# Second mix layer of a two-layer graph network: value products in units between the spreads, out products between the attention batches

## The chip, the cores and the metric

The kernel runs on one NeuronCore of a Trainium2 chip. The metric is device time in microseconds (us) of one launch; lower is better. The time before is 1348.62 us, the median of three runs (1344.18 to 1350.04).

## The reference

1250 nodes with 512 features and 20000 edges pass two layers. A layer adds a graph convolution and a "mix" (attention) of the normalised rows to the rows, and then an expert stage. The change lies in the mix of the second layer, from its value products on, and in the normalisation that follows it. With B = 1, S = 1250 tokens, H = 8 heads of 64 features:

```python
qkv = x @ W_qkv.T + b_qkv                       # x: (1, 1250, 512)
q, k, v = split(qkv.reshape(B, S, H, 3 * D))    # per head
q = sigmoid(q)
k = sigmoid(k)
i = sum(q * sum(k, 1), 3)
o = sum(k * sum(q, 1), 3)
i_hat = sum(q * sum(k / o, 1), 3)
o_hat = sum(k * sum(q / i, 1), 3)
vw = v * softmax(o_hat, 1)
kv = einsum('bshd,bshe->bsde', k, vw)
r = einsum('bshd,bsde->bshe', q / i, kv) * sigmoid(i_hat)
out = r.reshape(B, S, E) @ W_out.T + b_out
...
x = x + gnn(xn) + out
x = x + ffn(layernorm(x))
```

The sums over axis 1 run over all tokens. In the last product each token's eight heads attend to each other; no token sees another there. The kernel takes ten tokens (a group, 80 rows) in one matmul and masks what belongs to different tokens.

## The kernel before

Everything is written by hand: each engine has its own list of instructions, and semaphores order them across engines. A `nc.Block()` ends with all engines in step. PSUM is `bank`, eight banks of 512 columns. `xn_c` holds the normalised rows with features on partitions (four blocks `b` of 128). The stage has two blocks of its own.

The first block (before: L1295 to L1464) goes as follows on PE. Eight head products (L1307) give q and k of one head each, 1250 columns in five pieces of 250, in the three banks 0 to 2 or 3 to 5 by turns; ScalarE takes the sigmoid and its sums (L1370). `values_of(m)` (L1317) makes v for two heads in the same three banks, with weights in the upper third of `wqkv1`, which lies in the room of `qi`; VectorE adds the bias and lays v into `kv` (L1398). A small product with `swap` (L1338, L1355) moves the sums of q under k and back. `token_sums` (L1324) multiply all eight heads of qk with 16 columns of sums, in three chunks of 500, 500 and 250 tokens; VectorE inverts them (L1412), ScalarE takes the high part (L1374), VectorE the low part (L1417). `spread_rows(h)` (L1332) spreads the two parts of 16 rows over 128 partitions for head h: six matmuls. VectorE weights q and k with them and sums (L1432). Then the swap and the token sums come once more, maxima and softmax (L1439 to L1457), and a second round of eight spreads, behind each of which VectorE writes a pair of products (L1461, L1462) into `qi` and `kv`.

The second block (L1467 to L1565) has 25 batches of five groups. `scores(n)` (L1484, and turns of v, L1487) needs the masks of batch n-2 to be taken; VectorE masks the scores (L1542, into `pm_sb`, which lies in the room of `xn_c`) and copies the turned v (L1544); `values(n)` (L1497) needs both; ScalarE copies the result into `r_c` (L1560, L1561). Only when all 25 are copied do the ten out products run (L1512, 125 tokens each, banks 6 and 7 by turns). VectorE adds each to `x_res` (L1549) and takes its statistics (L152, L154); after five tiles come variance, root (ScalarE, L163), `norm_rstd` and the normalised rows (L179, five kept in `norm_rows`); PE turns them (`norm_turn`, L191, two banks) and ScalarE copies them into `xn_c` (`norm_columns`, L197).

The last block (from L1586) needs the whole of `xn_c` for a mean, picks one expert, and ends with its products.

Of the kernel before, what the change touches and what calls it, by code (L numbers as in the profile page):

```python
# [24 lines left out]
P = 128  # L25
# [54 lines left out]
def build(nc, t):  # L80
    with ExitStack() as top:
# [1005 lines left out]
        with ExitStack() as layer1:  # L1087
            qi = sb("qi", [P, H * N], scope=layer1)
            qi_h = qi[:].rearrange("p (h n) -> p h n", h=H)
            wqkv1 = qi[:, 0:KB * 3 * D].rearrange("p (b n) -> p b n", b=KB)  # L1090
# [11 lines left out]
            with ExitStack() as scope:  # L1102
# [17 lines left out]
                with nc.Block() as block:  # L1120
# [85 lines left out]
                    def _(sp):  # L1206
# [6 lines left out]
                        sp.dma_start(wqkv1, blocks(t["L1_mix_W_qkv"])).then_inc(s_w1l, 16)  # L1213
# [42 lines left out]
            with ExitStack() as scope:  # L1256
# [3 lines left out]
                free = xn_c[:].rearrange("p b n -> p (b n)")  # L1260
                pm_sb = free[:, 0:2 * BATCH * GW].rearrange("p (q n) -> p q n", q=2)
# [36 lines left out]
                with nc.Block() as block:  # L1298
                    @block.tensor
                    def _(pe):  # L1300
                        pe.wait_ge(s_w1l, 48)
                        for h in range(H):
                            if h >= 2:
                                pe.wait_ge(s_qkc, h - 1)
                            for c in range(NC5):
                                for b in range(KB):
                                    ins = nc.tensor.matmul(banks3(h % 2)[:, c, 0:CW], wqkv1[:, b, h * P:(h + 1) * P],  # L1307
                                                           xn_c[:, b, c * CW:(c + 1) * CW], start=b == 0, stop=b == KB - 1)
                            ins.then_inc(s_qk, 1)
                        def values_of(m):  # L1310
                            if m < 2:
                                pe.wait_ge(s_qkc, H - 1 + m)
                            else:
                                pe.wait_ge(s_vcp, 2 * m - 2)
                            for c in range(NC5):
                                for b in range(KB):
                                    ins = nc.tensor.matmul(banks3(m % 2)[:, c, 0:CW], wqkv1[:, b, 2 * D + m * P:2 * D + (m + 1) * P],  # L1317
                                                           xn_c[:, b, c * CW:(c + 1) * CW], start=b == 0, stop=b == KB - 1)
                            ins.then_inc(s_v, 1)
# [15 lines left out]
                        values_of(0)  # L1335
                        pe.wait_ge(s_qkc, H)
                        pe.wait_ge(s_swap, 1)
                        nc.tensor.matmul(bank[:, 6, 0:H], swap[:], sums[:], start=True, stop=True).then_inc(s_sw, 1)  # L1338
                        values_of(1)
                        values_of(2)  # L1340
                        pe.wait_ge(s_lh, 1)
                        token_sums(0, 6)
                        token_sums(1, 7)
                        values_of(3)
                        pe.wait_ge(s_inv, 1)
                        token_sums(2, 6)
                        pe.wait_ge(s_lo, NC)
                        for h in range(H):
                            if h < 2:
                                pe.wait_ge(s_vcp, 2 * KB - 2 + 2 * h)  # L1350
                            else:
# [3 lines left out]
                        nc.tensor.matmul(bank[:, 6, 0:H], swap[:], sums2[:], start=True, stop=True).then_inc(s_sw, 1)  # L1355
                        pe.wait_ge(s_lh, 2)
                        pe.wait_ge(s_ioc, H)
                        for c in range(NC):
                            token_sums(c, c)
                        pe.wait_ge(s_lo, 2 * NC)  # L1360
                        for h in range(H):
                            if h >= 2:
                                pe.wait_ge(s_kt, h - 1)
                            spread_rows(h).then_inc(s_hat, 1)

                    @block.scalar
                    def _(act):
                        for h in range(H):
                            act.wait_ge(s_qk, h + 1)
                            nc.scalar.activation(by5(qk[:, h, 0:N]), head_chunks(h % 2), ACT.Sigmoid, bias=bias_c[:, h:h + 1],  # L1370
                                                 accum_out=sums[:, h:h + 1]).then_inc(s_qkc, 1)
                        for c, (a, w) in enumerate(CHUNKS):
                            act.wait_ge(s_inv, c + 1)
                            nc.scalar.copy(row_hi[:, a:a + w], inv[:, a:a + w]).then_inc(s_hi, 1)  # L1374
                        for c, (a, w) in enumerate(CHUNKS):
# [3 lines left out]
                        for c, (a, w) in enumerate(CHUNKS):  # L1379
                            nc.scalar.activation(ex_hat[:, a:a + w], bank[0:H2, c, 0:w], ACT.Exp, bias=nmax[:],  # L1380
                                                 accum_out=sm3[:, c:c + 1]).then_inc(s_ex, 1)
                        for c, (a, w) in enumerate(CHUNKS):
                            act.wait_ge(s_fac, c + 1)
                            nc.scalar.copy(row_hi[:, a:a + w], sig_hat[:, a:a + w]).then_inc(s_hi, 1)

                    @block.vector
                    def _(dve):
# [6 lines left out]
                        def v_bias(m):  # L1394
                            dve.wait_ge(s_v, m + 1)
                            for c in range(2):
                                rows = slice(c * HD, (c + 1) * HD)
                                V.tensor_scalar(kv[HD:P, :, 2 * m + c].rearrange("p (c g) s -> p c g s", c=NC5),  # L1398
                                                head_chunks(m % 2)[rows].rearrange("p c (g s) -> p c g s", s=GROUP),
                                                bias_c[rows, H + m:H + m + 1], None, ALU.add).then_inc(s_vcp, 1)  # L1400

                        def place_sums(n):
                            dve.wait_ge(s_sw, n)
                            chain(V.tensor_copy(sw[:], bank[:, 6, 0:H]))
# [14 lines left out]
                        v_bias(0)  # L1419
                        place_sums(1)  # L1420
                        v_bias(1)
                        v_bias(2)
                        inverse(0, 6)
                        inverse(1, 7)
                        low(0)
                        low(1)
                        v_bias(3)
                        inverse(2, 6)
# [38 lines left out]
                with nc.Block() as block:  # L1467
                    NB = GROUPS // BATCH

                    norm_rows = adj[0:TP, 0:HALF * D].rearrange("p (t d) -> p t d", t=HALF)  # L1470
# [5 lines left out]
                    def _(pe):  # L1476
# [24 lines left out]
                        for n in range(NB):  # L1501
                            scores(n)
                            if n >= 1:
                                values(n - 1)
                        values(NB - 1)
                        pe.wait_ge(s_rc, NB)

                        def out_product(i):
                            if i >= 2:
                                pe.wait_ge(s_oc, i - 1)  # L1510
                            for b in range(KB):
                                ins = nc.tensor.matmul(bank[0:TP, 6 + i % 2, :], r_c[:, b, i * TP:(i + 1) * TP], w_out[:, b],  # L1512
# [3 lines left out]
                        for i in range(HALF + 2):  # L1516
                            out_product(i)
                        turned = 0
                        for i in range(HALF + 2, NT):
                            for _ in range(2):  # L1520
                                if turned < HALF:
                                    norm_turn(pe, 3, turned, norm_rows)
                                    turned += 1
                            out_product(i)
                        for i in range(turned, NT):
# [10 lines left out]
                    def _(dve):  # L1536
                        mask4 = tokmask[0:GW, 0:GW].unsqueeze(1).to_broadcast([GW, BATCH, GW])
                        for n in range(NB):
                            dve.wait_ge(s_pm, n + 1)
# [5 lines left out]
                        chain = Chain(dve, dve_n)  # L1545
                        for c in range(2):
                            for i in range(c * HALF, (c + 1) * HALF):
                                dve.wait_ge(s_o, i + 1)
                                nc.vector.tensor_tensor(x_res[:, i], x_res[:, i], bank[0:TP, 6 + i % 2, :], ALU.add).then_inc(s_oc, 1)  # L1549
                                dve.wait_ge(s_oc, i + 1)  # L1550
                                ins = norm_stats(dve, 3, i)
                            chain(ins)
                            norm_variance(c)
                            norm_apply(dve, chain, 3, c, norm_rows)

                    @block.scalar
                    def _(act):
# [4 lines left out]
                        for c in range(2):  # L1562
                            norm_root(act, 3, c)
                            for i in range(c * HALF, (c + 1) * HALF):
                                norm_columns(act, 3, i, xn_c)  # L1565
# [152 lines left out]
```

## Time and profile before

| | |
|---|---|
| median of three runs | 1348.62 us (1344.18 to 1350.04) |
| the profiled execution's own time | 1351.04 us |
| its span, first to last instruction | 1349.2 us |
| mean granted TensorE clock | 0.888 of full speed |
| PE busy | 1115.8 us (83%) |
| PE weight loads busy | 802.9 us (60%) |
| VectorE (DVE) busy | 591.0 us (44%) |
| ScalarE (ACT) busy | 251.0 us (19%) |
| GpSimd (POOL) busy | 171.9 us (13%) |

Shares are averages over stages with different limits. PE means the matmuls, PEld the weight loads that run beside them. The clock is a share of full speed: 1.00 is 2.4 GHz and 0.50 is 1.2 GHz; a value between them over a stretch says that both levels were granted in it. A busy PE is one that has a matmul under way, at whichever clock.

### The profile page before, as it was taken

The numbers are of one execution on the slowest core, as the hardware profiler recorded it, in microseconds if no ns is written. First come the engines' busy times: TensorE is split into PE (matmuls) and PEld (weight loads), VectorE is DVE, ScalarE is ACT, GpSimd is POOL, SyncE is SP. The second block draws the span as 40 slices with busy tenths as digits, with TensorE's granted clock in tenths as the row PEclk, the third lists the DMA queues.
The fourth block names the chain that finished last, engine by engine and source line by source line (L and its number), as shares of the span: only waits on it lengthen the run. The fifth ranks groups of instructions, "written<-read, shape, count | busy, mean of one in ns | idle before, by whom it ended". The sixth has DMA issues, their size and how long they took to land. (4 is left out here: it accounts for less than half of the span.)

```text
span 1349.2 us, 15848 instructions
## 1 busy us (share of the span) xinstructions
PE 1115.8 (83%) x5373; PEld 802.9 (60%) x5373; DVE 591.0 (44%) x1478; ACT 251.0 (19%) x542; POOL 171.9 (13%) x155
## 2 busy tenths in 40 slices
PE   0299999999999109999999995478999987899928
PEld 0155458744443109899889894236788662688426
DVE  3498761144443304453545462735300463632564
ACT  0042221111000013423223331030011001022030
POOL 0001013000000350511133141500000000000000
PEclk9999999999998659999999997689999967555959
DMA  8300003000000563450541443430000000000012
GB/s 300 142 1 2 1 2 141 1 0 0 0 0 0 181 175 109 164 179 31 180 164 56 155 179 107 126 139 2 1 0 1 0 0 0 0 1 1 0 40 76
DMA packets 40625, 89.79 MB, mean 67 GB/s; under 512 B 10316, under 2 KB 11397, under 8 KB 40559
## 3 DMA queue, kind: packets, MB, share of 16 engines
q1 hardware_dynamic: 23330, 49.31, 10.4%
q0 software_dynamic: 15968, 37.05, 8.5%
q10 hardware_dynamic: 1260, 2.56, 0.6%
q8 instruction: 40, 0.66, 0.2%
q14 instruction: 27, 0.21, 0.1%
HBM read 65.46 MB, written 23.41 MB: 66 GB/s over the span
## 5 line engine op out<-in xcount | busy, mean ns | idle before, releaser
L1025 PEld LDWEIGHTS bank<-slot_c,w_sb 128*128 128x128 f32 x1536 | 177.5, 194 | 3.0 <-DVE slot_c L1064 1.2
L1025 PE MATMUL bank<-slot_c,w_sb 128*128 128x128 f32 x1536 | 177.8, 277 | 0.8 <-DVE slot_c L1064 0.8
L1055 ACT ACTIVATE hid<-bank,b_sb 128x128 f32<-128x128 f32 x192 | 70.5, 367 | 204.2 <-PE bank L1025 204.1
L969 POOL TENSOR_TENSOR w_lo<-w_sb,w_hi 128x512 fp32r<-128x512 f32 x64 | 80.0, 1282 | 220.8 <-ACT w_hi L1043 220.8
L1074 DVE CAST hid_hi<-hid 128x128 fp32r<-128x128 f32 x192 | 62.1, 323 | 54.9 <-ACT hid L1055 54.9
L494 PE MATMUL bank<-hot_pair,hot_src 125*125 125x500 bf16 x175 | 49.1, 404 | 37.8 <-DVE hot_pair L436 37.1
L1034 PE MATMUL bank<-w_hi,hid_hi 128*128 128x512 f32 x192 | 77.2, 402 | 0.0
L1034 PE MATMUL bank<-w_lo,hid_hi 128*128 128x512 f32 x192 | 75.1, 391 | 0.0
L1034 PE MATMUL bank<-w_hi,hid_lo 128*128 128x512 f32 x192 | 74.8, 389 | 0.0
L240 PE MATMUL bank<-w_kv,xn_c 128*125 128x512 f32 x160 | 73.0, 599 | 0.0
L1307 PE MATMUL bank<-xn_c,qi 128*128 128x250 f32 x320 | 69.4, 380 | 2.8 <-PEq L1217 2.8
L1307 PEld LDWEIGHTS bank<-xn_c,qi 128*128 128x128 f32 x320 | 61.6, 193 | 10.7 <-issue 3.2
L1076 DVE TENSOR_TENSOR hid_lo<-hid,hid_hi 128x128 fp32r<-128x128 f32 x192 | 63.9, 333 | 6.6
L1082 DVE TENSOR_TENSOR y_sb<-bank,b_sb 128x512 f32<-128x512 f32 x24 | 16.6, 692 | 105.8 <-PE bank L1034 105.8
L1007 PE MATMUL bank<-ident,slot_r 128*128 128x128 f32 x100 | 15.9, 283 | 55.9 <-DMA slot_r<-slots_x 55.9
L494 PEld LDWEIGHTS bank<-hot_pair,hot_src 125*125 125x125 bf16 x175 | 24.3, 142 | 60.7 <-DVE hot_pair L436 48.1
L436 DVE TENSOR_SCALAR hot_pair<-iota,pair 125x500 bf16<-125x500 f16 x175 | 59.5, 340 | 0.0
L935 POOL DMA_INDIRECT slots_x<-rows,place_i x20 | 24.0, 1198 | 231.6 <-DVE place_i L920 225.8
L1398 DVE TENSOR_SCALAR adj<-bank,bias_c 64x1250 f32<-64x1250 f32 x8 | 12.2, 1519 | 92.0 <-PE bank L1317 91.8
L435 DVE TENSOR_SCALAR hot_src<-iota,src_lo 125x125 bf16<-125x125 f16 x175 | 46.2, 264 | 13.3 <-PE bank L494 7.8
L240 PEld LDWEIGHTS bank<-w_kv,xn_c 128*125 128x125 f32 x160 | 28.4, 187 | 29.8 <-issue 29.0
L1007 PEld LDWEIGHTS bank<-ident,slot_r 128*128 128x128 f32 x100 | 11.7, 145 | 57.4 <-DMA slot_r<-slots_x 57.4
(302 smaller groups left out, 1934.8 us busy)
## 6 DMA issues: line engine op xcount, KB each, us to landing
w_sb<-in_L_ffn_w POOLq DMA_DIRECT2D x12, 2048.0 KB, 11.1
w_sb<-in_L_ffn_w SPq DMA_DIRECT2D x4, 2048.0 KB, 10.4
slots_x<-zeros SPq DMA_DIRECT2D x14, 512.0 KB, 11.0
slot_r<-slots_x SPq DMA_DIRECT2D x25, 256.0 KB, 2.8
slots_y<-y_sb SPq DMA_DIRECT2D x24, 256.0 KB, 2.0
qi<-in_L_mix_W_qkv SPq DMA_DIRECT2D x1, 3072.0 KB, 11.9
x_res<-in_x ACTq DMA_DIRECT2D x2, 1250.0 KB
out_x<-x_res SPq DMA_DIRECT2D x10, 250.0 KB
```

The costliest lines, as they stand in the source:

```text
L240: ins = nc.tensor.matmul(out, xn_c[:, b, i * TP:(i + 1) * TP], w_kv[:, b, g * D:(g + 1) * D], start=b == 0, stop=b == KB - 1)
L435: V.tensor_scalar(hot_src[:, k], iota[0:TP, 0:TP], src_lo[:, bass.ds(first + k, 1)], None, ALU.is_equal)
L436: V.tensor_scalar(hot_pair[:, k], iota[0:TP, :], 512.0 * w, pair[:, bass.ds(first + k, 1)], ALU.add, ALU.is_equal).then_inc(s_hot, 1)
L494: nc.tensor.matmul(bank[0:TP, w % 2, 0:WC], hot_src[:, k], hot_pair[:, k], start=k == 0, stop=False, skip_group_check=True).then_inc(s_use ...
L969: nc.gpsimd.tensor_tensor(w2_lo[:, e % 2, f], w2_sb[:, e % 2, f], w2_hi[:, e % 2, f].bitcast(F32), ALU.subtract).then_inc(s_wlo, 1)
L1007: ins = nc.tensor.transpose(turn_p[:, b], slot_r[:, b * P:(b + 1) * P], ident[:])
L1025: ins = nc.tensor.matmul(hid_p[:, f % 4], w1_sb[:, q, b, f * P:(f + 1) * P], slot_c[:, b], start=b == 0, stop=b == KB - 1)
L1034: ins = nc.tensor.matmul(y_p, left[:, f], right[:, q, f], start=f == 0 and k == 0, stop=f == FB - 1 and k == 2)
L1055: nc.scalar.activation(hid[:, f], hid_p[:, f % 4], ACT.Gelu, bias=b1_sb[:, q, f:f + 1]).then_inc(s_gelu, 1)
L1074: nc.vector.tensor_copy(hid_hi[:, f], hid[:, f]).then_inc(s_hhi, 1)
L1076: nc.vector.tensor_tensor(hid_lo[:, f], hid[:, f], hid_hi[:, f].bitcast(F32), ALU.subtract).then_inc(s_hlo, 1)
L1307: ins = nc.tensor.matmul(banks3(h % 2)[:, c, 0:CW], wqkv1[:, b, h * P:(h + 1) * P], xn_c[:, b, c * CW:(c + 1) * CW], start=b == 0, stop=b ...
```

## The change

Value products: the four `values_of(m)` of 1250 columns become twenty `value_unit(u)` of 250 columns in banks 6 and 7 by turns. Five run ahead of the first spreads, three between them, one behind the second swap, four behind the second token sums, seven between the second spreads. Their weights get a load and a place of their own (in the adjacency's room, `w_v1`), and the bias is added by ScalarE (`v_bias(u)`, two pieces of 64 partitions a unit), not by VectorE.

Second block: out product i runs as soon as the batches that hold its 125 tokens are copied (`ready[i]` is 3, 5, 8, 10, 13, 15, 18, 20, 23, 25), between the scores of batch n+1 and the values of batch n, in bank 6 alone. VectorE adds and takes statistics (`out_tile`) ahead of the next batch's mask. From tile 5 on it also writes one normalised row tile per out product; two turns run between the batches and eight behind the last, in bank 7 alone. `pm_sb` moves to the room of `qk` and `norm_rows` keeps four tiles, not five.

```diff
 def turn_bank(which, i):
-    return (7, 2)[i % 2] if which == 0 else (6 if which == 1 else 0) + i % 2
+    return (7, 2)[i % 2] if which == 0 else 7 if which == 3 else (6 if which == 1 else 0) + i % 2
...
-    if i >= 2:
-        pe.wait_ge(s_evac, base + i - 1)
+    behind = 1 if which == 3 else 2
+    if i >= behind:
+        pe.wait_ge(s_evac, base + i - behind + 1)
...
-sp.dma_start(wqkv1, blocks(t["L1_mix_W_qkv"])).then_inc(s_w1l, 16)
+sp.dma_start(wqk1, blocks(t["L1_mix_W_qkv"])[:, :, 0:2 * D]).then_inc(s_w1l, 16)
...
+sp.dma_start(w_v1, blocks(t["L1_mix_W_qkv"])[:, :, 2 * D:3 * D]).then_inc(s_w1v, 16)
...
+def value_unit(u):
+    m, c = u // NC5, u % NC5
+    if u == 0:
+        pe.wait_ge(s_w1v, 16)
+    if u >= 2:
+        pe.wait_ge(s_vcp, u - 1)
+    for b in range(KB):
+        ins = nc.tensor.matmul(bank[:, 6 + u % 2, 0:CW], w_v1[:, b, m * P:(m + 1) * P],
+                               xn_c[:, b, c * CW:(c + 1) * CW], start=b == 0, stop=b == KB - 1)
+    ins.then_inc(s_v, 1)
...
 for h in range(H):
...
     spread_rows(h).then_inc(s_io, 1)
+    if h in (1, 3, 5):
+        value_unit(5 + h // 2)
...
+value_unit(8)
 pe.wait_ge(s_lh, 2)
-pe.wait_ge(s_ioc, H)
 for c in range(NC):
     token_sums(c, c)
+for u in range(9, 13):
+    value_unit(u)
 pe.wait_ge(s_lo, 2 * NC)
 for h in range(H):
...
     spread_rows(h).then_inc(s_hat, 1)
+    if h >= 1:
+        value_unit(12 + h)
...
+def v_bias(u):
...
+    for k in range(2):
+        rows = slice(k * HD, (k + 1) * HD)
+        ins = nc.scalar.activation(kv[HD:P, c * GROUPS // NC5:(c + 1) * GROUPS // NC5, 2 * m + k],
+                                   bank[rows, 6 + u % 2, 0:CW].rearrange("p (g s) -> p g s", s=GROUP),
+                                   ACT.Identity, bias=bias_c[rows, H + m:H + m + 1])
+    ins.then_inc(s_vcp, 1)
...
+scores(0)
+for n in range(NB):
+    if n + 1 < NB:
+        scores(n + 1)
+    for i in tiles_after(n):
+        out_product(i)
+        if i >= HALF + 2:
+            norm_turn(pe, 3, i - HALF - 2, norm_rows)
+    values(n)
+for i in tiles_after(NB):
+    out_product(i)
+for i in range(2, NT):
+    norm_turn(pe, 3, i, norm_rows)
...
+def out_tile(i):
+    dve.wait_ge(s_o, i + 1)
+    nc.vector.tensor_tensor(x_res[:, i], x_res[:, i], bank[0:TP, 6, :], ALU.add).then_inc(s_oc, 1)
...
+for n in range(NB):
+    for i in tiles_after(n - 1):
+        out_tile(i)
     dve.wait_ge(s_pm, n + 1)
```

How this moves instructions, at three places. First PE, from the head products to the first spread; before, with L1307 the head products, L1317 the value products, L1338 the swap, L1324 the token sums and L1332 the spread:

```order
L1307 MATMUL bank<-xn_c,qi 128x250 x160
L1317 MATMUL bank<-xn_c,qi 128x250 x20
L1338 MATMUL bank<-sums,swap 128x8
L1317 MATMUL bank<-xn_c,qi 128x250 x40
L1324 MATMUL bank<-qk,sw 16x500 x16
L1317 MATMUL bank<-xn_c,qi 128x250 x20
L1324 MATMUL bank<-qk,sw 16x250 x8
L1332 MATMUL bank<-row_hi,select 128x2x250
```

All 80 matmuls of the value products stand ahead of the first spread. The same place in the change:

```order
L1313 MATMUL bank<-xn_c,qi 128x250 x160
L1323 MATMUL bank<-xn_c,adj 128x250 x8
L1345 MATMUL bank<-sums,swap 128x8
L1323 MATMUL bank<-xn_c,adj 128x250 x4
L1330 MATMUL bank<-qk,sw 16x500 x16
L1330 MATMUL bank<-qk,sw 16x250 x8
L1323 MATMUL bank<-xn_c,adj 128x250 x8
L1338 MATMUL bank<-row_hi,select 128x2x250
```

20 of the 80 (five units of four) are left there, and the three chunks of token sums follow each other.

Second PE again, at the end of the batches before (L1484 and L1487 scores and turned v of the last batch, L1497 the values of two batches, L1512 the out products, L191 the turns):

```order
L1484 MATMUL bank<-qi,adj 80x80
L1487 MATMUL bank<-ident,adj 80x64
L1497 MATMUL bank<-xn_c,vg_sb 64x80 x10
L1512 MATMUL bank<-w_out,r_c 125x512 x28
L191 MATMUL bank<-ident,adj 128x125 x8
L1512 MATMUL bank<-w_out,r_c 125x512 x4
```

Seven out products of four matmuls stand in a row behind the last values. In the change, at the first of them (L1506 and L1509 scores and turned v, L1528 an out product, L1519 values):

```order
L1506 MATMUL bank<-qi,adj 80x80
L1509 MATMUL bank<-ident,adj 80x64
L1528 MATMUL bank<-w_out,r_c 125x512 x4
L1519 MATMUL bank<-qk,vg_sb 64x80 x5
L1506 MATMUL bank<-qi,adj 80x80
L1509 MATMUL bank<-ident,adj 80x64
```

One out product stands between the scores of a batch and the values of the batch ahead of it.

Third VectorE, behind the last batches before (L1542 mask, L1544 copy, L1549 addition, L152 and L154 statistics):

```order
L1542 TENSOR_TENSOR xn_c<-bank,tokmask 80x400
L1544 COPY vg_sb<-bank 80x320
L1549 TENSOR_TENSOR x_res<-x_res,bank 125x512
L152 BN_STATS stats<-x_res 125x6
L154 BN_AGGR moments<-stats 125x2
L1549 TENSOR_TENSOR x_res<-x_res,bank 125x512
```

and in the change at the first out product (L1576 mask, L1578 copy, L1560 addition):

```order
L1576 TENSOR_TENSOR qk<-bank,tokmask 80x400
L1578 COPY vg_sb<-bank 80x320
L1560 TENSOR_TENSOR x_res<-x_res,bank 125x512
L152 BN_STATS stats<-x_res 125x6
L154 BN_AGGR moments<-stats 125x2
L1576 TENSOR_TENSOR qk<-bank,tokmask 80x400
L1578 COPY vg_sb<-bank 80x320
```

The addition and the statistics of a tile now stand ahead of a batch's mask and copy.

## Rows read from the trace of the kernel before

**Rows 1.** Stage table: stretch, its us, busy us of each engine (instructions), PEclk, DMA.

```profile
1038.50:1092.70 54.20, 51.52 (x213) 34.81 (x211) 22.47 (x16) 3.01 (x5) 0.00 (x0) 1.00 0.00 1
1092.70:1111.40 18.70, 17.09 (x48) 13.92 (x48) 11.72 (x16) 0.00 (x0) 0.00 (x0) 0.50 0.00 0
1111.40:1131.40 20.00, 19.52 (x50) 5.25 (x50) 1.68 (x4) 1.15 (x2) 0.00 (x0) 0.87 0.00 1
1131.40:1139.40 8.00, 0.01 (x1) 0.02 (x1) 5.61 (x15) 5.02 (x11) 0.00 (x0) 0.63 0.00 0
1139.40:1166.00 26.60, 19.23 (x48) 14.34 (x49) 23.28 (x16) 0.00 (x0) 0.00 (x0) 0.50 0.00 0
1166.00:1243.20 77.20, 76.47 (x625) 68.86 (x625) 24.20 (x50) 15.93 (x51) 0.00 (x0) 0.50 0.01 1
1243.20:1290.60 47.40, 42.94 (x120) 21.19 (x120) 22.23 (x52) 7.26 (x13) 0.00 (x0) 0.90 0.00 0
1290.60:1349.20 58.60, 32.22 (x128) 25.57 (x128) 30.52 (x43) 8.32 (x9) 0.00 (x0) 0.76 0.22 67
```

**Rows 2.** Order of time, value products to inverse rows: start us, us, engine, line.

```profile
1047.24 16.75 PEld L1317 LDWEIGHTS bank<-xn_c,qi 128*128 128x128 f32 x80
...
1064.32 13.59 PE L1324 MATMUL bank<-qk,sw 128*16 128x500 f32 x32
...
1081.24 1.31 DVE L1417 TENSOR_TENSOR row_lo<-ex_hat,row_hi 16x500 fp32r<-16x500 f32 x2
...
1086.46 3.55 PE L1324 MATMUL bank<-qk,sw 128*16 128x250 f32 x16
...
1090.05 1.71 DVE L1412 RECIPROCAL ex_hat<-bank 16x250 f32<-16x250 f32 x1 [0.41 <-PE bank L1324]
```

**Rows 3.** Order of time, first spreads: first matmul of two spreads, one weighting.

```profile
1094.94 0.62 PE L1332 MATMUL bank<-row_hi,select 16*128 16x500 f32 x1
...
1097.04 0.62 PE L1332 MATMUL bank<-row_hi,select 16*128 16x500 f32 x1
...
1097.27 1.46 DVE L1432 CUSTOM_DVE_ANT_1 qi<-qk,bank 128x1250 f32<-128x1250 f32 x1 [0.63 <-PE bank L1332]
```

**Rows 4.** Order of time on VectorE, two of the 25 attention batches.

```profile
1172.06 0.57 DVE L1542 TENSOR_TENSOR xn_c<-bank,tokmask 80x400 f32<-80x400 f32 x1 [2.10 <-PE bank L1487]
1172.55 0.48 DVE L1544 COPY vg_sb<-bank 80x320 f32<-80x320 f32 x1
1175.13 0.57 DVE L1542 TENSOR_TENSOR xn_c<-bank,tokmask 80x400 f32<-80x400 f32 x1 [2.11 <-PE bank L1487]
```

**Rows 5.** Order of time on VectorE, PE and ScalarE: out products and normalisation.

```profile
1251.83 0.69 DVE L1549 TENSOR_TENSOR x_res<-x_res,bank 125x512 f32<-125x512 f32 x1 [1.80 <-PE bank L1512]
...
1253.28 0.18 DVE L154 BATCH_NORM_AGGREGATE moments<-stats 125x2 f32<-125x6 f32 x1
...
1273.94 3.60 PE L1512 MATMUL bank<-w_out,r_c 128*125 128x512 f32 x8
1277.38 0.59 PE L191 MATMUL bank<-ident,adj 125*128 125x125 f32 x4
...
1285.18 4.75 PE L191 MATMUL bank<-ident,adj 125*128 125x125 f32 x20 [3.77 <-DVE adj L179]
...
1286.32 0.58 ACT L197 COPY xn_c<-bank 128x500 f32<-128x500 f32 x1 [2.79 <-PE bank L191]
```

**Rows 6.** Single line L1560, copies of a batch's result: duration ns min/median/max.

```profile
L1560 ACT COPY r_c<-bank x25: 318/319/320, 1170.5 to 1242.5; 64x200 f32<-64x200 f32 x25
```

**Rows 7.** Order of time on VectorE, second spreads: first and last of eight pairs.

```profile
1141.87 1.45 DVE L1461 TENSOR_TENSOR qi<-qi,bank 64x1250 f32<-64x1250 f32 x1 [2.54 <-PE bank L1332]
...
1164.02 1.46 DVE L1462 TENSOR_TENSOR adj<-bank,qk 64x1250 f32<-64x1250 f32 x1
```

**Rows 8.** Stage table, columns as in rows 1: the first us of the out products.

```profile
1243.00:1247.00 4.00, 3.78 (x6) 1.73 (x7) 0.00 (x0) 1.45 (x2) 0.00 (x0) 0.61 0.00 0
```

**Rows 9.** DMA issues: tensors, queue, count, KB each, us to landing.

```profile
qi<-in_L_mix_W_qkv SPq DMA_DIRECT2D x1, 3072.0 KB, 11.9
```

More of the change, by code:

```diff
@@ L1298, in build, with _ @@
                 with nc.Block() as block:
+                    @block.sync
+                    def _(sp):
+                        sp.dma_start(w_v1, blocks(t["L1_mix_W_qkv"])[:, :, 2 * D:3 * D]).then_inc(s_w1v, 16)
                     @block.tensor
@@ L1381, in _ @@
                                                  accum_out=sm3[:, c:c + 1]).then_inc(s_ex, 1)
+                        for u in range(9, 11):
+                            v_bias(u)
                         for c, (a, w) in enumerate(CHUNKS):
@@ L1384, in _ @@
                             nc.scalar.copy(row_hi[:, a:a + w], sig_hat[:, a:a + w]).then_inc(s_hi, 1)
+                        for u in range(11, 4 * NC5):
+                            v_bias(u)
                     @block.vector
@@ L1392, in _ @@
                         V.tensor_copy(swap[:, HD:P], ident[:, 0:HD]).then_inc(s_swap, 1)
[L1394 to L1400, printed above, removed]
                         def place_sums(n):
                             dve.wait_ge(s_sw, n)
-                            chain(V.tensor_copy(sw[:], bank[:, 6, 0:H]))
+                            chain(V.tensor_copy(sw[:], bank[:, 5, 0:H]))
                             V.tensor_tensor(sw2[:].rearrange("p (h k) -> p h k", k=H2 + 2)[:, :, 0:2],
@@ L1418, in low @@
                                             ALU.subtract).then_inc(s_lo, 1)
-                        v_bias(0)
                         place_sums(1)
[L1421 to L1424, printed above, removed]
+                        inverse(0, 0)
+                        inverse(1, 1)
                         low(0)
                         low(1)
-                        v_bias(3)
-                        inverse(2, 6)
+                        inverse(2, 2)
                         low(2)
@@ L1468, in build, with tiles_after @@
                     NB = GROUPS // BATCH
-                    norm_rows = adj[0:TP, 0:HALF * D].rearrange("p (t d) -> p t d", t=HALF)
+                    norm_rows = adj[0:TP, H * N:H * N + 4 * D].rearrange("p (t d) -> p t d", t=4)
+                    ready = [-(-(i + 1) * TP // (BATCH * GROUP)) for i in range(NT)]
+                    def tiles_after(n):
+                        return [i for i in range(NT) if ready[i] == n]
                     def score_bank(q):
@@ L1544, in _ @@
                             nc.vector.tensor_copy(vg_sb[0:GW, n % 2], bank[0:GW, 2 + n % 2, 0:BATCH * HD]).then_inc(s_vgc, 1)
[L1545 to L1554, printed above, removed]
+                        for i in tiles_after(NB - 1) + tiles_after(NB):
+                            out_tile(i)
+                        norm_rstd(dve, chain, 3, 1)
+                        for i in range(HALF, NT):
+                            norm_row(dve, 3, i, norm_rows)
                     @block.scalar
@@ L1561, in _ @@
                             nc.scalar.copy(r_out(n, 1), r_in(n, 1)).then_inc(s_rc, 1)
[L1562 to L1565, printed above, removed]
+                            for i in tiles_after(n):
+                                if i == HALF:
+                                    norm_root(act, 3, 0)
+                                if i >= HALF + 2:
+                                    norm_columns(act, 3, i - HALF - 2, xn_c)
+                        norm_root(act, 3, 1)
+                        for i in range(2, NT):
+                            norm_columns(act, 3, i, xn_c)
             with ExitStack() as scope:
```

81 lines of the change are left out of this document (37 added, 44 removed).

## The prediction, made before the changed kernel ran

> **What bounds the kernel now.** I read the stage table first (busy time of each engine and granted clock, stretch by stretch), then the order of time of each stage, then single lines. The last part of the page's chain lies in the final stage, which the diff leaves alone, so the stage table carries the argument. [rows 1] cut the program from the end of the query and key products (1038.5 us) to its end (1349.2) into eight stretches. The reader is to see three things. PE is the bound in most of them: 51.52 of 54.20 us, 17.09 of 18.70, 19.52 of 20.00, 76.47 of 77.20. PE does nothing in the 8.00 us of the softmax, and waits for VectorE in 1139.4 to 1166.0 (DVE 23.28 of 26.60). And the clock: in both stretches of spreads and in all attention batches PE got 0.50, its lower level (1.2 GHz), though it was busy almost throughout; in the value products and out products it got about 1.00 (2.4 GHz). Work that moves from a stretch at one level into a stretch at the other changes its price by two, so the clock decides most of the terms.
>
> **Prices.** 40 weight loads and matmuls make a value product of five units: 80 took 16.75 us [rows 2], so one unit of 250 columns (8 of them) costs 1.68 us at the high level and 3.35 at the low. Token sums cost 13.59 + 3.55 = 17.1 us [rows 2]. A spread starts 2.10 us after the one before it (1094.94 and 1097.04) at the low level, so 1.05 at the high; VectorE's weighting behind it takes 1.46 [rows 3]. An attention batch comes every 3.07 us at the low level [rows 4], half scores, half values. An out product takes 3.44 us (1273.94 to 1277.38) at the high level, 6.9 at the low [rows 5].
>
> **First spread.** Ahead of it PE now has 5 units instead of 20: 5 x 1.68 = 8.4, the swap 0.4, token sums 17.1: 25.9 us. The inverse rows of the last chunk follow: 2.6 us (reciprocal at 1090.05 [rows 2], first spread at 1092.7 [rows 1]) to 3.9 (two subtractions of together 1.31 [rows 2] now stand ahead of that reciprocal). I take 3.9, since the third token sums no longer stand behind a value product; two of the five units cover 3.4 of it. 26.4 against 54.2: **-27.8**. The cover is PE's own work, so nothing is exposed if it runs late. VectorE loses eight bias additions there; 40 ScalarE pieces take them over, at an estimated 0.40 us each (200 columns take 0.32 [rows 6]), 0.8 a unit, 16 us in all on an engine that is busy 3.01 of 54.20 us.
>
> **First spreads.** If the clock stays high as in the products ahead: 8 x 1.05 + 3 units 5.0 = 13.4, then 2.3 until VectorE has weighted the last head: 15.7 against 18.7, **-3.0**. At the low level it would be 28.5.
>
> **Second swap and token sums.** Before, 0.87 granted over 20.0 us is 5.2 us at the low level, which cost 2.6. Unit 8 is added (1.68) and hides the placing of the sums. PE still has only two spreads and a wait of 2 us ahead of the swap, so I keep the 2.6: 0.6 + 1.7 + 17.0 + 2.6 = 21.9, **+1.9**.
>
> **Softmax.** Units 9 and 10 run at once; 11 and 12 wait for ScalarE, which biases 9 and 10 (1.6 us) only behind the Exp pieces, ahead of the high rows that VectorE waits for. VectorE's own normalising covers most of that. 8.3 against 8.0: **+0.3**.
>
> **Second spreads.** VectorE's pairs bound it: eight from 1141.87 to 1165.48 [rows 7], 2.95 each. A spread and a unit cost PE 2.73 at the high level, 5.45 at the low. High: 1.05 + 0.1 + 23.6 + 0.5 to the next block = 25.3 against 26.6, **-1.3**. Seven units (11.8 us) vanish under VectorE.
>
> **Batches, out products, third normalisation.** Before 77.2 + 47.4 = 124.6 us. Now the batches start at the low level again (the last unit ends one pair, some 3 us, ahead of the block's end, and PE then has nothing to do; batches alone stayed at 0.50 for 77 us [rows 1]). Five scores and three values come before the first out product: 8 x 1.54 = 12.3 us. Out products raised the clock before: they began at 1243.2, and 0.61 over 1243 to 1247 [rows 8] puts the rise at 2.9 us behind their start. One costs 2.9 + 2.0 = 4.9 us when it begins low. The new wait is on VectorE: a batch's mask now stands behind the previous tile's addition and statistics, 1251.83 to 1253.46 [rows 5], and its own mask and copy take 1.0 [rows 4], so with some 0.2 at either end the values of that batch start 3.0 us behind the out product. PE has 1.5 us of other halves meanwhile at the high level, 3.07 at the low: the wait shows at the high level alone, 1.5 us per tile. A gap of two batches: 4.9 + 3.0 + 1.7 = 9.6, 10.0 with the normalised rows that five tiles add; one of three, whose end runs low again: 4.9 + 3.0 + 1.7 + 3.1 = 12.7, say 12.8. Five and four: 101.2. The end has its last out product 4.9, addition, statistics and root 2.3, then eight column copies of 0.58 [rows 5] with seven turns between, which one bank now keeps apart: 1.3 us a turn and copy at the high level (two), 1.7 at the low (five; a turn was 0.95 there, 4.75 for five [rows 5]). 4.9 + 2.3 + 0.6 + 2.6 + 8.5 = 18.9. Sum 12.3 + 101.2 + 18.9 = 132.4: **+7.8**. Bounds: 111.9 (high all through) and 143.1 (low between out products).
>
> **Covered.** The value weights, 1 MB, load behind the head products, 8 x 5 pieces of a unit's size, 67 us; 3 MB landed in 11.9 us [rows 9]. If that cover went, PE would wait up to 11.9. On SP the load stands alone in its block. The last 58.6 us stay.
>
> **Sum.** -27.8 - 3.0 + 1.9 + 0.3 - 1.3 + 7.8 = -22.1. The profiled execution took 1351.04 us, 0.2% above the median of 1348.62: **1328.9**, forecast 1329. About 0.5% (1341.9 to 1355.4) is what a measurement of this kernel can tell from no change.
>
> **Rivals.** *The batches keep the high level.* Once an out product has raised the clock, batches of half the length follow so closely that it holds. For: each gap now starts at the high level. Against: VectorE's wait leaves PE idle 1.5 us in each gap. Gaps of 8.1 and 9.8 us plus 2.5 for rows and root: 82.2, with start and end 111.9, -12.7 instead of +7.8: 1308.4. Chance 0.13.
>
> *The clock falls back behind every out product.* Then 4.9 + 2 or 3 x 3.07: 11.1 and 14.1 a gap, 143.1 in all, +18.5: 1339.6. For: 0.50 in 1166.0 to 1243.2, PE busy 76.47 of 77.20 [rows 1]. Against: each gap begins with half a batch at the high level. Chance 0.17. The Trainium skill (TensorE: Matmul & The Clock Gate, section A second HAM failure mode: psum-queue depth-cycling) speaks against the change in this way: cycling through PSUM banks with small idle times between groups of matmuls makes the clock swing, and throughput pays for each fall and rise. By that rule the sum would be this rival's; my forecast takes it for the long gaps alone. No run here shows yet which it is.
>
> *The spreads hold the clock low in spite of the units, and the kernel is slower.* Place: both stretches of spreads. For: 0.50 in both [rows 1]. Against: the units are the instructions of the value products, which got 1.00 over 54.20 us. Price: 28.5 instead of 15.7, and 8 x 2.1 + 7 x 3.35 + 1.5 = 41.8 instead of 25.3: +29.3, 1358. It decides once both stay low; one alone still leaves a gain. Chance 0.05.
>
> *Nothing is gained*, because a wait for ScalarE's pieces takes back what the units save: for that they would have to hold PE up by 22 us, and they last 16 in all. 1349, chance 0.03.
>
> **How the numbers follow.** Forecast 0.62 (its own range 1316 to 1338), rivals 0.13, 0.17, 0.05, 0.03. 1310 to 1340 leaves out the two last, half of the first rival and a little of the second, 0.2 together. Faster by over 0.5%: forecast and two rivals less 0.02, 0.90; the same 0.05; slower 0.05.
>
> **What would show it.** First spread some 26 us behind the last head product, against 54; clock near 1.00 through both stretches of spreads; seven units under VectorE's pairs of 2.95 us; in the batches a clock between 0.50 and 1.00 that rises at out products, gaps of about 10 and 13 us, and waits of the value matmuls for VectorE of about 1.5 us. From the first scores to the last column about 132 us: 112 means the first rival, 143 the second. Clock 0.50 in the spreads would make the forecast wrong.

## The result and the profile after

The changed kernel took **1328.65 us** (median of 4 runs, 1324.81 to 1329.00) against 1349.21 (4 runs, 1344.18 to 1350.04) for the kernel before beside it: ratio 0.9849, 95% interval 0.9818 to 0.9879. The profiled execution took 1328.49 us, span 1326.3 (before 1349.2), mean granted clock 0.917 (before 0.888).

The stage table of the changed kernel, columns as in [rows 1]: the first seven rows answer to its eight (batches and out products are one stretch now), the last five are pieces of those rows.

```profile
1038.40:1064.50 26.10, 25.86 (x91) 11.99 (x89) 10.12 (x8) 6.92 (x14) 0.00 (x0) 1.00 0.00 1
1064.50:1086.70 22.20, 20.38 (x72) 15.48 (x72) 11.45 (x16) 3.50 (x8) 0.00 (x0) 0.75 0.00 1
1086.70:1108.50 21.80, 21.75 (x58) 7.54 (x58) 1.68 (x4) 2.08 (x4) 0.00 (x0) 0.87 0.00 0
1108.50:1117.20 8.70, 7.24 (x34) 5.92 (x33) 5.69 (x15) 7.71 (x17) 0.00 (x0) 1.00 0.00 0
1117.20:1144.10 26.90, 25.35 (x105) 19.15 (x104) 23.28 (x16) 7.41 (x16) 0.00 (x0) 0.94 0.00 1
1144.10:1268.90 124.80, 103.09 (x745) 66.82 (x745) 44.95 (x102) 23.28 (x63) 0.00 (x0) 0.83 0.00 1
1268.90:1326.30 57.40, 31.31 (x128) 24.97 (x128) 30.53 (x43) 8.32 (x9) 0.00 (x0) 0.77 0.22 68
...
1144.10:1151.30 7.20, 6.70 (x105) 6.10 (x105) 3.78 (x8) 1.91 (x6) 0.00 (x0) 1.00 0.01 3
1071.30:1078.70 7.40, 7.40 (x21) 5.56 (x20) 3.29 (x6) 0.93 (x2) 0.00 (x0) 0.55 0.01 2
1151.30:1163.10 11.80, 10.87 (x70) 6.05 (x69) 3.34 (x8) 1.27 (x4) 0.00 (x0) 1.00 0.01 1
1163.10:1176.00 12.90, 11.97 (x84) 7.79 (x84) 4.24 (x9) 1.91 (x6) 0.00 (x0) 0.74 0.00 0
1176.00:1184.00 8.00, 7.07 (x59) 4.47 (x60) 3.31 (x7) 1.28 (x4) 0.00 (x0) 1.00 0.01 2
```

| stretch | before | predicted | after |
|---|---|---|---|
| to the first spread | 54.20 | 26.4 | 26.10 |
| first spreads | 18.70 | 15.7 | 22.20 |
| second swap, token sums | 20.00 | 21.9 | 21.80 |
| softmax | 8.00 | 8.3 | 8.70 |
| second spreads | 26.60 | 25.3 | 26.90 |
| batches, out products, normalisation | 124.6 | 132.4 | 124.80 |
| rest | 58.60 | 58.6 | 57.40 |

The total came out where it was forecast, but two terms missed, by +6.5 and by -7.6 us, and offset each other: that the sum fits is luck. The second spreads came out 1.6 us over and the rest 1.2 under. In the first spreads the clock fell: 0.55 over 1071.30 to 1078.70, with PE busy for 7.40 of those 7.40 us. The batches, which were to begin at the low level, began at 1.00: the first out product starts 7.2 us behind the first scores.

PE of the changed kernel in order of time (start, us, engine, line): the second spread, two value units, the first scores, the first out product and the values on both sides of it.

```profile
1065.76 0.38 PE L1338 MATMUL bank<-row_hi,select 16*128 16x500 f32 x1
...
1066.97 1.96 PE L1323 MATMUL bank<-xn_c,adj 128*128 128x250 f32 x8
1068.85 0.49 PE L1338 MATMUL bank<-row_hi,select 16*128 16x500 f32 x1
...
1078.77 3.65 PE L1323 MATMUL bank<-xn_c,adj 128*128 128x250 f32 x8
...
1144.16 0.27 PE L1506 MATMUL bank<-qi,adj 64*80 64x80 f32 x1 [1.61 <-PEq L1300]
...
1151.32 3.70 PE L1528 MATMUL bank<-w_out,r_c 128*125 128x512 f32 x8
1154.94 0.91 PE L1519 MATMUL bank<-qk,vg_sb 80*64 80x80 f32 x10
1157.65 0.88 PE L1519 MATMUL bank<-qk,vg_sb 80*64 80x80 f32 x10 [0.93 <-DVE qk L1576]
```

The same unit costs 1.96 us at one level and 3.65 at the other. Ahead of the first scores PE stood still for only 1.61 us. The second values behind the out product wait 0.93 us for VectorE, and VectorE's rows of that moment show why:

```profile
1155.05 0.69 DVE L1560 TENSOR_TENSOR x_res<-x_res,bank 125x512 f32<-125x512 f32 x1 [4.36 <-PE bank L1528]
1155.77 0.69 DVE L152 BATCH_NORM_STATS2 stats<-x_res 125x6 f32<-125x512 f32 x1
1156.50 0.18 DVE L154 BATCH_NORM_AGGREGATE moments<-stats 125x2 f32<-125x6 f32 x1
1156.60 0.55 DVE L1576 TENSOR_TENSOR qk<-bank,tokmask 80x400 f32<-80x400 f32 x1
1157.07 0.48 DVE L1578 COPY vg_sb<-bank 80x320 f32<-80x320 f32 x1
...
1163.06 0.69 DVE L1560 TENSOR_TENSOR x_res<-x_res,bank 125x512 f32<-125x512 f32 x1 [4.63 <-PE bank L1528]
```

VectorE idles 4.36 us until the out product ends, although the next batch's scores have long been there: the addition stands ahead of that mask in its queue. The mask comes at 1156.60, the copy ends at 1157.55, and the values start at 1157.65. The first gap (1155.05 to 1163.06) is 8.0 us at 1.00; in the next, 1163.10 to 1176.00, the clock is down to 0.74, and in the third it is back at 1.00. The nine gaps between the ten additions are 8.0, 13.0, 8.0, 9.7, 9.9, 17.1, 10.2, 13.4 and 10.1 us, together 99.4. PE's waits of this kind in the whole stretch (what waited, for what: us in total, times, longest):

```profile
PE bank L1519 <- DVE qk L1576: 12.9, 9, 3.9
```

There are nine, one in each gap: 0.93 us in each of the first four, up to 1.82 later, and 3.92 in the sixth, where VectorE also waits for ScalarE's root and writes the first normalised row tile.

### The profile page after: what moved, and what is told of

Its sections match the earlier page's. It is cut to its first block and busy times, and to the rows that moved or that the text cites. A ratio compares the mean times of both kernels' runs of the same rounds, so it can differ in the third digit from the quotient of the medians.

```text
span 1326.3 us, 15889 instructions
## 1 busy us (share of the span) xinstructions
PE 1092.1 (82%) x5373; PEld 771.7 (58%) x5373; DVE 577.0 (44%) x1470; ACT 269.3 (20%) x582; POOL 172.1 (13%) x155
## 5 line engine op out<-in xcount | busy, mean ns | idle before, releaser
L1075 DVE CAST hid_hi<-hid 128x128 fp32r<-128x128 f32 x192 | 61.9, 322 | 54.8 <-ACT hid L1056 54.7
L1083 DVE TENSOR_TENSOR y_sb<-bank,b_sb 128x512 f32<-128x512 f32 x24 | 16.6, 692 | 105.8 <-PE bank L1035 105.8
L1528 PE MATMUL bank<-w_out,r_c 128*125 128x512 f32 x80 | 47.8, 751 | 0.7 <-ACT r_c L1590 0.7
```

Of the source, the lines that this page charges most:

```text
L1075: nc.vector.tensor_copy(hid_hi[:, f], hid[:, f]).then_inc(s_hhi, 1)
L1528: ins = nc.tensor.matmul(bank[0:TP, 6, :], r_c[:, b, i * TP:(i + 1) * TP], w_out[:, b], start=b == 0, stop=b == KB - 1)
```

## The experiments

The kernel before took 1349.39 us (7 runs) beside the first four, 1350.41 (8) beside the next four and 1351.71 (9) beside the last; ratios are against those. "The first block" is everything up to the last spread, "the second" the attention batches to the last column.

### Units alone

The second block of the change is taken back, with its banks and rooms:

```diff
-scores(0)
 for n in range(NB):
-    if n + 1 < NB:
-        scores(n + 1)
-    for i in tiles_after(n):
-        out_product(i)
...
-    values(n)
+    scores(n)
+    if n >= 1:
+        values(n - 1)
+values(NB - 1)
...
+for i in range(HALF + 2):
+    out_product(i)
```

> The first block as changed (value units between the spreads), the second block as before (25 batches, then ten out products). Theory: the batches of the change began at the high level because the units kept PE at it up to the block's end, and a batch took 1.70 us there against 3.07 at 0.50; batches without out products have no wait for VectorE's additions, so they hold the high level to the end: some 25 x 1.70 = 43 us instead of 77.2, and the total is about 1294 us (1290 to 1303). Rival: batches alone fall to 0.50 whatever level they begin at; then the second block costs what it did before the change and the total is the time before less the first block's gain (26.1 + 22.2 + 21.8 + 8.7 + 26.9 = 105.7 against 127.5, so 21.8): 1327 us.

Measured: 1295.83 us, the median of 1293.89, 1294.68, 1296.98 and 1327.52. The ratio, 0.9597 (0.9572 to 0.9623), rests on the three that agree, whose median is 1294.68. Its stage table: batches, then out products and normalisation.

```profile
1142.10:1184.50 42.40, 41.68 (x615) 37.46 (x616) 24.12 (x50) 14.88 (x47) 0.00 (x0) 1.00 0.01 2
1184.50:1233.70 49.20, 44.05 (x130) 21.97 (x130) 22.22 (x52) 8.32 (x17) 0.00 (x0) 0.90 0.00 0
```

The 25 batches take 42.40 us at 1.00, and before took 77.20 at 0.50 [rows 1]; no line of theirs differs. So the theory holds in this trace: begun at the high level, the batches stay there. The run of 1327.52 us had a mean clock of 0.903 instead of 0.93; that is the time the rival gives, but no trace of it exists, so whether its batches fell to 0.50 stays open.

### Out products alone

The first block of the change is taken back instead:

```diff
-for u in range(2):
-    value_unit(u)
+values_of(0)
...
-value_unit(2)
+values_of(1)
+values_of(2)
...
-    if h in (1, 3, 5):
-        value_unit(5 + h // 2)
...
-    if h >= 1:
-        value_unit(12 + h)
```

> The first block as before, the second block as changed (out products and first normalised rows between the batches). Theory: the batches begin at 0.50 here, as the prediction had assumed for the whole change, so this block shows the prediction's +7.8 us (12.3 us to the first out product, gaps of about 10 and 13 us): about 1357 us. Rival: the second block costs what it costs in the changed kernel whatever it begins with, 124.8 against 124.6 us: 1349 us. A second rival: the interleaving alone gains, and would show as under 1345 us.

Measured: 1357.83 us (1354.30 to 1359.14), ratio 1.0063 (1.0044 to 1.0082). Its second block: up to the first out product, and from there to the last column.

```profile
1163.10:1176.50 13.40, 13.38 (x107) 11.79 (x108) 3.87 (x8) 1.91 (x6) 0.00 (x0) 0.50 0.01 1
1176.50:1293.60 117.10, 95.95 (x639) 60.64 (x638) 41.18 (x94) 21.36 (x57) 0.00 (x0) 0.81 0.00 1
```

With a start at 0.50 the block costs 130.5 us, against 132.4 predicted and 124.8 in the change: 13.4 us to the first out product (12.3 predicted, 7.2 in the change), nine gaps of together 98.7 (101.2 predicted), 18.4 for the end. So this half of the change by itself loses: 8.4 us between the medians, of which the traced execution, the fastest of the four, shows 5.9 in this block (130.5 against 124.6). The two halves don't add: -54.7 and +8.4 would be -46.3, and both together gave -20.6.

### The clock raised ahead of the batches

The kernel before, with one insertion behind its last spread:

```diff
+for k in range(16):
+    nc.tensor.matmul(bank[:, 7, :], ident[:], w_out[:, k % KB], start=True, stop=True)
```

> The kernel before with 16 matmuls of 128 x 512 columns more, into a bank that nothing reads, between the last spread and the first scores; every output is computed as before. They take 7 us at 0.50 and 3.5 at 1.00, some 3 of it beside VectorE's last pair. Theory: the level at which the batches begin is the level they keep, so 77.2 us become about 43 and the total falls by 28 to 33 us: about 1319 us (1316 to 1322). Rival: batches alone fall back to 0.50 after a few us; the total is 1347 to 1354 us.

Measured: 1325.45 us (1324.30 to 1329.56), ratio 0.9817 (0.9799 to 0.9835). The inserted matmuls, then the batches:

```profile
1164.00:1179.70 15.70, 15.40 (x35) 6.59 (x34) 3.44 (x3) 0.00 (x0) 0.00 (x0) 0.91 0.00 0
...
1164.01 15.36 PE L1366 MATMUL bank<-w_out,ident 128*128 128x512 f32 x32
...
1179.70:1222.30 42.60, 41.88 (x618) 37.66 (x619) 24.11 (x50) 15.11 (x48) 0.00 (x0) 1.00 0.01 2
```

The mechanism is as the theory has it, 42.60 us at 1.00 for the same 25 batches: the level at which they begin is worth 34.6 us. The cost of the insertion was mis-sized: the 16 matmuls ran as 32 instructions and took 15.36 us, not 3.5 to 7 (an out product of four such matmuls, 8 instructions in 3.60 us [rows 5], could have told). Net of that, work that computes nothing took 24 us off the kernel, about as much as the whole change, whose interval overlaps this one.

### The mask ahead of the addition

The changed kernel with one move on VectorE:

```diff
 for n in range(NB):
-    for i in tiles_after(n - 1):
-        out_tile(i)
     dve.wait_ge(s_pm, n + 1)
...
     nc.vector.tensor_copy(vg_sb[0:GW, n % 2], bank[0:GW, 2 + n % 2, 0:BATCH * HD]).then_inc(s_vgc, 1)
+    for i in tiles_after(n - 1):
+        out_tile(i)
```

> The changed kernel with a batch's mask and copy on VectorE ahead of the previous tile's addition and statistics instead of behind them. Theory: the values of a batch with an out product ahead of them no longer wait 1.0 to 1.3 us, and PE's idle time there is what lets the clock fall in some gaps; ten waits of 1.0 us are 10 us, and with a clock nearer 1.00 up to 25: 1304 to 1319 us. Rival: the waits go, but the clock falls for another reason, or the additions run late and the next out product waits for them: no change, 1328 us, within 3.

Measured: 1304.41 us (1300.74 to 1307.39), ratio 0.9655 (0.9631 to 0.9679), 24 us under the change. PE around the first two out products:

```profile
1153.87 3.70 PE L1528 MATMUL bank<-w_out,r_c 128*125 128x512 f32 x8
1157.49 0.91 PE L1519 MATMUL bank<-qk,vg_sb 80*64 80x80 f32 x10
1159.20 0.91 PE L1519 MATMUL bank<-qk,vg_sb 80*64 80x80 f32 x10
1160.90 3.70 PE L1528 MATMUL bank<-w_out,r_c 128*125 128x512 f32 x8
```

No wait is left here, the gaps are 7.04 and 8.74 us, and the clock holds until the sixth addition; PE's waits for the mask in the whole block, then its stage table in three pieces:

```profile
PE bank L1519 <- DVE qk L1574: 2.2, 1, 2.2
...
1146.70:1196.20 49.50, 49.05 (x454) 33.11 (x455) 24.28 (x51) 9.56 (x30) 0.00 (x0) 1.00 0.01 2
1196.20:1210.10 13.90, 11.68 (x85) 7.90 (x86) 5.72 (x16) 3.29 (x8) 0.00 (x0) 0.75 0.01 1
1210.10:1247.50 37.40, 28.77 (x209) 19.03 (x208) 16.21 (x37) 10.20 (x25) 0.00 (x0) 0.88 0.00 0
```

Eight of the nine waits are gone and one of 2.2 us is left: 10.7 us less by themselves. The block costs 24 less (100.8 against 124.8); the rest comes with the clock, which stayed up for the first 49.50 us and is 0.92 over the block instead of 0.83. PE's list of instructions is the same in both kernels, so the order on VectorE's queue is the cause. One gap of 13.9 us is left, with the wait of 2.2 us in it.

### A unit behind each spread

The kernel with the units alone, with one unit fewer ahead of the first spread (ScalarE's bias pieces move along):

```diff
-for u in range(2):
-    value_unit(u)
+value_unit(0)
...
     spread_rows(h).then_inc(s_io, 1)
-    if h in (1, 3, 5):
-        value_unit(5 + h // 2)
+    if h < 4:
+        value_unit(4 + h)
```

> The first block as changed, but one unit behind each of the spreads 0 to 3 (one unit less ahead of the first spread), the second block as before, as in the run with the units alone (1295.8 us). Theory: the clock fell in the first spreads of the changed kernel because two spreads of 16 rows stood in a row between units; with a unit behind each the level holds, and the first spreads take 8 x 1.05 + 4 x 1.68 + 2.3 = 17.4 us (22.2 in the changed kernel) behind a front that is 1.7 us shorter: 41.8 us against 48.3, and the total falls by 5 to 6 us to about 1290. Rival: spreads with units lose the level however they are mixed; then the stage takes 21 us or more and the total stays at 1296 us. In both, if the attention batches fall to 0.50 in a run, that run takes some 33 us more.

Measured: 1292.58 us (5 runs, 1291.19 to 1294.39), ratio 0.9568 (0.9554 to 0.9583). Its stage table: the front, spreads 0 to 3 with their units, all first spreads.

```profile
1038.60:1063.20 24.60, 24.34 (x84) 10.47 (x83) 10.12 (x8) 6.02 (x12) 0.00 (x0) 1.00 0.00 1
1063.20:1076.10 12.90, 12.90 (x57) 9.86 (x57) 5.86 (x8) 3.48 (x8) 0.00 (x0) 1.00 0.00 0
...
1063.20:1084.50 21.30, 19.26 (x81) 14.82 (x81) 11.63 (x16) 4.41 (x10) 0.00 (x0) 0.90 0.00 1
```

Half right. With a unit behind each spread the level holds at 1.00 for 12.90 us, and the front is 24.60 as expected. But a spread and a unit take 3.2 us there (12.90 for four), not 1.05 + 1.68 = 2.73, and behind them come four bare spreads that wait for VectorE's weighting (1.46 each [rows 3]) and in which the clock falls after all. The stage costs 21.30 instead of 17.4, and the total is 2.1 us lower (against 1294.68), not 5 to 6; since the intervals of the two ratios overlap (0.9554 to 0.9583, 0.9572 to 0.9623), that gain is not shown by the totals.

### The root a batch earlier

The mask-first kernel, with ScalarE's root for the first five tiles moved up:

```diff
+if HALF - 1 in tiles_after(n - 1):
+    norm_root(act, 3, 0)
 for i in tiles_after(n):
-    if i == HALF:
-        norm_root(act, 3, 0)
```

> The changed kernel with the mask first (1304.4 us), and ScalarE's root for tiles 0 to 4 one batch earlier. Theory: the one gap of 13.9 us there (additions at 1196.20 and 1210.07, others 7.04 and 8.74) is VectorE's wait for the root and its table load, in which PE stood still and lost the high level; with the root early the gap becomes about 9 to 10 us and the total about 1300 us. Rival: the normalising itself, not the wait, holds the masks up and the level falls there all the same: 1304 us, within 2.

Measured: 1300.18 us (1299.83 to 1300.43), ratio 0.9627 (0.9611 to 0.9644). The second block up to the sixth addition, and the gap that was 13.90:

```profile
1141.40:1190.90 49.50, 49.05 (x454) 33.11 (x455) 24.27 (x51) 11.05 (x32) 0.00 (x0) 1.00 0.01 2
1190.90:1200.40 9.50, 8.80 (x85) 6.04 (x86) 5.59 (x16) 1.91 (x6) 0.00 (x0) 1.00 0.01 2
```

The gap is 9.50 us at 1.00: it was VectorE's wait for root and table load (1.28 us on ScalarE's queue), with the masks behind it, as the theory has it. PE's wait there fell from 2.22 to 0.70 us; what is left of it is the normalising itself. The total is 4 us lower, but the two intervals overlap, so it is the gap that shows the gain.

### Mask first, behind a start at the low level

The kernel with the out products alone, with the move of the mask:

```diff
-    for i in tiles_after(n - 1):
-        out_tile(i)
     dve.wait_ge(s_pm, n + 1)
```

> The first block as before, the second block as changed but with the mask ahead of the addition on VectorE (the run with the out products alone had it behind: 1357.8 us). The batches begin at 0.50 here. Theory: the first out product raises the clock and, without the wait for VectorE, the level holds from there: the block takes the 100.8 us that it took with the mask first behind the units, and some 7 more for four batches and an out product that begin at 0.50: about 108 us instead of 130.5, so about 1335 us. Rival: behind a start at 0.50 the level falls back behind every out product whatever VectorE does: 1355 us or more.

Measured: 1334.74 us (1333.60 to 1343.14), ratio 0.9904 (0.9870 to 0.9938). Its second block up to the first out product, and from there to the sixth addition:

```profile
1168.10:1182.00 13.90, 13.87 (x107) 11.84 (x108) 4.84 (x10) 1.91 (x6) 0.00 (x0) 0.50 0.00 1
1182.00:1224.20 42.20, 42.20 (x348) 26.83 (x347) 19.52 (x41) 7.65 (x24) 0.00 (x0) 0.98 0.01 1
```

From a start at 0.50 the out product raises the level, and with PE busy 42.20 of 42.20 us it stays. The block takes 106.1 us, 108 expected. So the wait on VectorE's queue weighs more in the changed kernel than the level at its start: 23 us between this run and the out products alone, against the 6 us by which the change's second block (124.8) stands under that of the out products alone (130.5).

### All three edits, and two banks for the turns

The changed kernel with a unit behind each of spreads 0 to 3, the mask first and the root early (the three diffs above):

> The changed kernel with all three edits: a unit behind each of spreads 0 to 3, the mask first, the root a batch earlier. If each theory holds the gains add: 1304.4 - 4 - 5.5 = 1295 us (1291 to 1299). If the root's wait or the spreads' level is not what it is taken for: 1300 to 1305 us. Either way it tells whether the interleaved out products, put right, come level with leaving them out (1295.8 us).

Measured: 1297.09 us (5 runs, 1296.59 to 1300.96), ratio 0.9610 (0.9591 to 0.9629): within the range, and 4.5 us above the plain second block with the same first one. What is left lies at the end, so the last kernel gives the turns two banks from tile 2 on:

```diff
-    return (7, 2)[i % 2] if which == 0 else 7 if which == 3 else (6 if which == 1 else 0) + i % 2
+    return (7, 2)[i % 2] if which == 0 else (7 if i < 2 or i % 2 else 0) if which == 3 else (6 if which == 1 else 0) + i % 2
...
-    behind = 1 if which == 3 else 2
+    behind = 1 if which == 3 and i < 2 else 2
```

> The kernel with all three edits (1297.1 us), and from tile 2 on two banks in turn for the turned rows instead of one. Theory: its end (last addition at 1224.31 to the last column copy at 1238.16, columns 1.83 us apart) is bound by turn and copy taking turns on one bank; with two the columns come at about the 1.0 us that they take in the plain order, seven gaps of 1.83 become some 1.0, and the total falls by 5 to 6 us to about 1292 us, level with the plain order of the second block (1292.6 us). Rival: the turns are bound by PE or ScalarE, not by the bank: 1297 us.

Measured: **1289.71 us** (5 runs, 1287.77 to 1293.23), ratio 0.9554 (0.9534 to 0.9574). The end behind the last addition with one bank:

```profile
1224.30:1238.70 14.40, 6.97 (x32) 4.53 (x30) 5.50 (x15) 4.68 (x9) 0.00 (x0) 0.67 0.00 0
```

and with two:

```profile
1139.60:1221.70 82.10, 79.73 (x716) 53.77 (x717) 40.62 (x88) 18.46 (x54) 0.00 (x0) 1.00 0.01 1
1221.70:1229.50 7.80, 4.22 (x32) 3.04 (x30) 5.28 (x15) 4.43 (x9) 0.00 (x0) 1.00 0.00 0
```

14.40 us become 7.80, somewhat more than expected; the clock no longer falls there either (0.67, now 1.00). The whole second block is 89.9 us, and the plain order behind the units took 91.6 (42.40 + 49.20). Put right, the interleaving comes level with leaving it out (the ratios, 0.9554 and 0.9568, lie within each other's intervals); the kernel beats the one before by 62 us and the change by 39.

## Why the prediction held in its total and not in its steps

**First spread, -27.8.** Right, and by its own reasoning: 26.10 against 26.4, PE busy 25.86 (25.9 predicted) and the first spread held up by 0.26.

**First spreads, -3.0: wrong, +3.5.** The step that failed is "the clock stays high as in the products ahead". Three units between eight spreads did not hold it: 0.75 over the stage. Why they did not stays open; a unit behind each spread did, for 12.90 us. Its price was low as well: halving the 2.10 us of a spread gave 1.05, but from 1065.76 over 1066.97 to 1068.85 a spread takes 1.21 at the high level and a unit 1.88. So 8 spreads and 3 units there would have been 8 x 1.21 + 3 x 1.88 + 2.3 = 17.6 us, and by this estimate the fall itself cost the other 4.6.

**Second swap and token sums, +1.9, and softmax, +0.3.** Right within 0.4 us.

**Second spreads, -1.3: wrong, +0.3.** Two steps failed. The high level did not hold at the start: behind two spreads in a row the first unit ran at the low level and took 3.61 us, 1.65 more than the next one, about the 1.6 us by which the stage is over the forecast. And "A spread and a unit cost PE 2.73" was mis-sized: they take 3.2 us, more than VectorE's pair of 2.95, so VectorE waits for PE and what the first unit lost is not made up.

```profile
1119.65 3.61 PE L1323 MATMUL bank<-xn_c,adj 128*128 128x250 f32 x8
...
1124.51 1.96 PE L1323 MATMUL bank<-xn_c,adj 128*128 128x250 f32 x8
...
1127.84 1.45 DVE L1478 TENSOR_TENSOR qi<-qi,bank 64x1250 f32<-64x1250 f32 x1 [0.30 <-PE bank L1338]
```

Before, PE was busy in this stretch for 19.23 of 26.60 us [rows 1], so "busy almost throughout" does not hold for it.

**Batches, out products, third normalisation, +7.8: wrong, +0.2.** The step that failed is "the batches start at the low level again". PE idled 1.61 us ahead of them, not 3, and the level held. What follows from a low start was sized well in its sum: the run with the out products alone measured 13.4 + 98.7 + 18.4 = 130.5 us, against 12.3 + 101.2 + 18.9. Gap by gap it was not: they are 8.0 to 16.6 us instead of 10.0 and 12.8, the longest with the wait for the root, for which the forecast's gaps have no term. From a high start it was 7.2 + 99.4 + 18.2 = 124.8: the high level was lost within two gaps, so only the first term shows the better start. The new wait on VectorE was foreseen, with its cause, at 1.5 us a tile; PE's nine waits are 0.93 to 3.92, 12.9 in all. That they cost the clock as well is priced only in the first rival (111.9 us for a block with a held level): with the mask first the block costs 100.8, with the root early as well 97.4.

**Rivals.** "The batches keep the high level" was priced 1308.4 and did not come about; the condition named against it, VectorE's wait, is what prevented it, since with the mask first the kernel took 1304.41. "The clock falls back behind every out product" did not hold either: 8.0 us gaps at 1.00 stand between those of 13. "The spreads hold the clock low" came about in part, with 0.75 over the first stretch and 0.94 over the second, and "Nothing is gained" is ruled out by the ratio. The rule of the Trainium skill weighed with the second rival (TensorE: Matmul & The Clock Gate, section A second HAM failure mode: psum-queue depth-cycling) puts the swings down to short idle times of PE between groups of matmuls. The trace agrees for the gaps: with 0.93 us or more of idling in each the clock swings and its mean is 0.83 over the block, though the first gap and others stay at 1.00, and without the waits the same banks are cycled at 1.00 for 49.50 us. In the first spreads the clock fell with PE busy throughout, so idling is not its only way down.

**What the prediction did not ask.** It priced the two halves against the same low start of the batches. The first half alone is worth 54.7 us, since its high level carries on into 25 batches (34.8 of the 54.7). The second half took 34 of these away, and three moves gave 35 back: 24 by the order on VectorE's queue, 4 by the earlier root, 7 by two banks for the turns.

## What to carry to other kernels

Where stretches run at two levels of TensorE's clock, price each by the level at which it begins, and price the parts of a change apart as well: one part may raise a level that another one loses. When work is woven into a chain between two engines, look at the queue of the engine that answers: what the chain waits for next belongs ahead of the woven-in work, and so does whatever that work itself will wait for, such as a root or a second bank.

## What the hardware showed beyond what was expected

The same 25 batches ran at 0.50 for 77.2 us, PE busy 76.47 [rows 1], and at 1.00 for 42.4 us, PE busy 41.68; the level at which they began is what differed. PE's busy share is all but the same in both, so it doesn't tell the level.

The clock also fell without any idling of PE since the first spread: 0.55 over 7.40 us of the first spreads in which PE was busy throughout, with spreads of 16 rows in pairs between units of 128 rows. With one unit behind each spread it held at 1.00 for 12.90 us. Why it falls in the one mix and not in the other was not tested further.
